# Eight mixer groups written out, in place of one group and a loop over seven

## The chip, the cores and the metric

The kernel runs on one core of one Trainium2 chip. The metric is the device time of one execution in microseconds (us); smaller is better. Three executions of the kernel before took 1715.86, 1718.26 and 1727.48 us.

## The reference

One layer on an input x of 4 x 256 tokens (1024 tokens) with 512 features, in f32. It normalizes x to xn and adds two branches to x.

- The mixer (a Mamba-2 layer with 128 heads of 64, state size 128, 8 groups of 16 heads, a causal convolution with 4 taps):

```python
proj = einsum('bsd,ed->bse', xn, in_proj_w)            # gate 8192 | hBC 8192 + 2*8*128 | dt 128
hBC  = silu(causal_conv(hBC) + conv_b)                  # -> hs, B, C
dt   = clip(softplus(dt + dt_bias), 0, 100)
Y    = Y_diag + Y_off + hs * D                          # chunked scan with exp of cumulated dt*A
g    = Y * silu(gate)
gg   = g * rsqrt(mean(g*g over the group's 1024) + eps) # one factor per token and group
out  = einsum('bsi,oi->bso', gg * norm_w, out_proj_w)
```

- The feed-forward branch: three ternary-weight products, (xn Wg) * (xn Wu), then Wd, inner size 1376.

## The kernel before, in words

There are two blocks. `prologue` normalizes x, computes dt and the decays (written to DRAM) and does the whole feed-forward branch; its last matmuls overlap with nothing of the mixer, whose first projection starts at 162.84 us of the trace. The rest of the time is `mixer`.

`mixer` works group by group, G = 8 groups. A group has 18 weight tiles of 128 rows (B, C, and eight pairs of x and gate), each projected for two halves of the tokens: 36 *quarter* steps, t = 0 to 35 (`QUARTERS`). A quarter of TensorE (L784 to L794) is 12 matmuls of 128x512: four slices of the features, three times, since each f32 product is made of a high and a low part (hi*hi, hi*lo, lo*hi). Around the projection, each engine's program does, in a fixed order written by hand in its `group(g, new, late)`, the other work of the quarter:

- TensorE (PE): the output projection of an eighth of tokens (`project_out`, six matmuls, L851 to L855), the scan's product `y_of` (L805, L809), the transpose of x (L820), B times C (`b_c`, L830, L831), the sum of squares (L862).
- ScalarE (ACT): the first tap of the convolution (L924), tanh, exponentials of the decays (L939 to L949), the high part of gated outputs (L960) and of weights (L897).
- VectorE (DVE): the other three taps (L1017), silu (L1037), the gate product (`gate_y`, L1065 and L1069), collection of output banks (L1097, L1100), and in the quarters 17 to 24 of a group `add_group` of the group before (L1113), which adds that group's output into `acc`.
- GpSimd (POOL): low parts of the weights (L1175) and of gated outputs (L1194), decays times B and C (L1185), the sum of squares (L1200).
- SyncE (SP) issues all loads: a weight tile (L739), output weights, rows of the decays (L750).

Work on a unit of group g starts in the quarters of g and ends in the first 20 quarters of group g + 1, so a call of `group` holds new work of g and late work of g - 1. `unit_at`, `out_at` say which. On each engine the program calls `group(0, True, False)` in the open, then runs `group(g, True, True)` as the body of a hardware loop `Fori(1, G)` whose counter g is a register (L769, L886, L1003, L1166, L1224), then `group(G, False, True)`, the tail, in the open again. The engines are in step through semaphores that only count up: a wait is on a count such as `g * QUARTERS + t - 2`. In the loop that count is worked out in registers ahead of the wait (in the trace: ALU_OP and FUSED_REGOPS of the sequencer), and addresses in DRAM and the slices of `c_tok`, `dt_tok` and `d0_tok` are formed from the register. In group 0 and in the tail they are constants.

Each of the five loops takes its branch back six times (after groups 1 to 6) and falls through once, after group 7. A *seam* below is the passage from quarter 35 of a group to quarter 0 of the next. Group 0 to group 1 is a seam without a branch.

Of the kernel before, what the change touches and what calls it, by code (L numbers as in the profile page):

```python
# [43 lines left out]
B, S, HID = 4, 256, 512  # L44
# [602 lines left out]
def mixer(nc, ps, xn_hi, xn_lo, acc, c_tok, dt_tok, d0_tok, mask, ident, ones1, w_raw, w_hi, w_lo, par,  # L647
          s_wraw, s_whi, s_wlo, w_in, w_out, decays, out):
    with ExitStack() as ctx:
# [67 lines left out]

        def bc_bank(g, b):

            return OUT_BANKS[1] if isinstance(g, int) and b % 2 else BANK_BC  # L720

        def conv(g, c):

            if isinstance(g, int) and g == 0 and c < TT:
                return acc_g[:, c, :]
            return cv[:, c % 2, :]

# [5 lines left out]
        with nc.Block() as block:  # L733
            @block.sync
            def _(sp):
                def load_tile(g, a):

                    wait(sp, s_wlo, g * TILES + a - 1)
                    sp.dma_start(w_raw[:, a % 2, :], w_in[g * TILES + a]).then_inc(s_wraw[a % 2], 16)  # L739

                def load_out(g, p):

                    wait(sp, s_wolo, g * 4 + p)
                    sp.dma_start(wo_raw[:, :, :], w_out[g * 4 + p]).then_inc(s_woraw, 16)

                def load_rows(g, u):

                    wait(sp, s_exp, g * 2 * UNITS + 2 * (u - 1))
                    n = u % 2
                    sp.dma_start(c_row[:, u % 2, :, :],  # L750
                                 decays[g, u // 2, :, n * HT:(n + 1) * HT].partition_broadcast(P)
                                 ).then_inc(s_row[u % 2], 16)

                def group(g, late):

                    for a in range(TILES):
                        if a >= 6:
                            load_rows(g, a - 6)
                        elif a < 4 and late:
                            load_rows(g - 1, a + 12)  # L760
                        if late or a >= 4:
                            load_tile(g, a)
                        if a in (6, 10, 14):
                            load_out(g, (a - 6) // 4)
                        if a == 0 and late:
                            load_out(g - 1, 3)

                group(0, False)
                with sp.Fori(1, G) as g:  # L769
                    group(g, True)  # L770
                load_rows(G - 1, 12)

                load_tile(G, 0)
                load_out(G - 1, 3)
                for u in range(13, UNITS):
                    load_rows(G - 1, u)
                for t in range(TT):
                    sp.wait_ge(s_add, (G - 1) * TT + t + 1)
                    sp.dma_start(out[t * P:(t + 1) * P, :], acc[:, t, :]).then_inc(s_out, 16)
                sp.wait_ge(s_out, 16 * TT)  # L780

            @block.tensor
            def _(pe):
# [39 lines left out]
                def b_c(g, b):  # L823

                    if b % 2 == 0:
                        pe.wait_ge(s_silu, g * CONVS + (3 if b == 0 else 4))

                    wait(pe, s_mask, b - 1 if isinstance(g, int) else g * B + b)
                    bank, c = bc_bank(g, b), b * S
                    pe.matmul(ps[:, bank, 0:S], bs[:, c:c + P], cs[:, c:c + S], start=True, stop=True)  # L830
                    pe.matmul(ps[:, bank, S:S + P], bs[:, c + P:c + S], cs[:, c + P:c + S],  # L831
                              start=True, stop=True).then_inc(s_bc, 1)
# [50 lines left out]
                            b_c(g, t - 5)  # L883

                group(0, True, False)
                with pe.Fori(1, G) as g:  # L886
                    group(g, True, True)
                group(G, False, True)

# [1 line left out]
            def _(act):  # L891
# [26 lines left out]
                def first_tap(g, t):  # L918
                    tile, _, c = kind(t)
                    act.wait_ge(s_whi, g * TILES + tile + 1)  # L920
                    act.wait_ge(s_proj, g * QUARTERS + t + 1)
                    if not (isinstance(g, int) and c < TT + 2):
                        act.wait_ge(s_silu, g * CONVS + c - 1)
                    act.activation(conv(g, c), ps[:, t % 3, :], ACT.Identity,  # L924
                                   bias=par[:, tile, 4:5], scale=par[:, tile, 3:4]).then_inc(s_conv, 1)
# [74 lines left out]
                            decay(g - at[0], at[1], 0)  # L1000

                group(0, True, False)
                with act.Fori(1, G) as g:  # L1003
                    group(g, True, True)
                group(G, False, True)

# [1 line left out]
            def _(dve):  # L1008
# [107 lines left out]
                def slices(g):  # L1116

                    wait(dve, s_exp, g * 2 * UNITS)
                    wait(dve, s_xdt, g * UNITS)
                    if isinstance(g, int):  # L1120
                        heads = slice(g * HG, (g + 1) * HG)
                    else:
                        heads = bass.ds(g * HG, HG)
                    dve.tensor_copy(c_g[:, :, :], c_tok[:, :, heads]).then_inc(s_slices, 1)
                    dve.tensor_copy(dt_g[:, :, :], dt_tok[:, :, heads]).then_inc(s_slices, 1)
                    dve.tensor_copy(d0_g[:, :, :], d0_tok[:, :, heads]).then_inc(s_slices, 1)
# [36 lines left out]
                                split_out(g - (p == 3), p)  # L1163

                group(0, True, False)
                with dve.Fori(1, G) as g:  # L1166
                    group(g, True, True)
                group(G, False, True)
                add_group(G - 1, TT - 1)
# [1 line left out]
            @block.gpsimd  # L1171
            def _(pool):
                def split_tile(g, a):
                    pool.wait_ge(s_whi, g * TILES + a + 1)
                    pool.tensor_tensor(w_lo[:, a % 2, :, :],  # L1175
                                       w_raw[:, a % 2, 0:HID].rearrange("p (k f) -> p k f", k=KC),
                                       w_hi[:, a % 2, :, :].bitcast(F32), ALU.subtract).then_inc(s_wlo, 1)

                def times_b_c(g, u):
                    n = u % 2  # L1180
                    pool.wait_ge(s_mask, g * B + (2 if n == 0 else 4))
                    for b in range(2):
                        pool.wait_ge(s_exp, g * 2 * UNITS + 2 * u + b + 1)
                        v = dec[:, u % 2, 2 * b:2 * b + 2, :, :].rearrange("p e c l -> p e (c l)")
                        pool.tensor_tensor(v, v, cb[:, 2 * n + b, :, :].rearrange("p c l -> p (c l)")  # L1185
                                           .unsqueeze(1).to_broadcast([P, 2, 3 * P]),
                                           ALU.mult).then_inc(s_m, 1)

                def gated(g, u):
                    j, n = u // 2, u % 2  # L1190
                    p = j // 2
                    span = slice(n * HT, (n + 1) * HT)
                    pool.wait_ge(s_ghi, g * UNITS + u + 1)
                    pool.tensor_tensor(g_lo[:, p % 2, j % 2, span], zs[:, j % 2, span],  # L1194
                                       g_hi[:, p % 2, j % 2, span].bitcast(F32), ALU.subtract).then_inc(s_glo, 1)
                    if u >= 2:
                        pool.wait_ge(s_sq, g * UNITS + u + 1)
                        if u >= 4:
                            pool.wait_ge(s_ssq, g * 14 + u - 3)
                        pool.tensor_tensor(ssq[:, span], ssq[:, span], xs[:, j % 2, span], ALU.add).then_inc(s_ssq, 1)  # L1200

                def norm_factor(g):

                    pool.wait_ge(s_half, 1)
                    pool.wait_ge(s_mean, g + 1)
                    pool.tensor_tensor(rg[:, :], mean[:, :], half[:, :], ALU.pow).then_inc(s_r, 1)

                def group(g, new, late):
                    for t in range(QUARTERS if new else 20):

                        if new and t % 2 == 0 and (t > 0 or late):
                            split_tile(g, t // 2 + 1)
                        at = unit_at(t, 9)
                        if at and (late if at[0] else new):
                            times_b_c(g - at[0], at[1])
                        at = unit_at(t, 12)
                        if at and (late if at[0] else new):
                            gated(g - at[0], at[1])
                        if t == (9 if new else 11) and late:
                            norm_factor(g - 1)  # L1220

                pool.memset(half[:, :], -0.5).then_inc(s_half, 1)
                group(0, True, False)
                with pool.Fori(1, G) as g:  # L1224
                    group(g, True, True)
                group(G, False, True)

# [62 lines left out]
```

## Time and profile before

| | |
|---|---|
| three executions | 1715.86, 1718.26, 1727.48 us, median 1718.26 |
| the profiled execution | its span, first to last instruction, is 1721.8 us; no other time of its own is given |
| PE busy | 1636.4 us, 95% |
| DVE, ACT, POOL busy | 1276.4, 1175.6, 1063.3 us |
| granted TensorE clock, mean | 0.984 |
| DMA | 138.17 MB, mean 80 GB/s |

Busy times are sums over instructions; matmuls overlap in TensorE's pipeline, so a busy PE is not one at its peak, and a clock of 0.5 makes it busy for longer with the same work. "issue" is time in which an engine waited for nothing that the profile shows. All views are of one execution, in us from the span's start.

### The profile page before, as it was taken

What the parts mean: (1) busy time and instruction counts of PE and PEld (TensorE: products, weight loads), DVE (VectorE), ACT (ScalarE), POOL (GpSimd) and SP (SyncE); (2) the same over time, 40 slices, a digit from 0 to 9 for tenths busy, and PEclk for the clock granted to TensorE, in tenths of its full rate; (3) what the DMA queues carried; (4) which work ended last, traced back from release to release, by engine and by line L of the source; (5) the groups of instructions that cost most, each with busy time, mean ns of one, the idle gap of its engine ahead of it and who ended that gap; (6) DMA issues with size and microseconds to landing.
All of it is one profiled execution on the core that took longest, in us unless ns stands there. A gap on an engine that the chain in (4) does not pass through costs nothing.

```text
span 1721.8 us, 28726 instructions
## 1 busy us (share of the span) xinstructions
PE 1636.4 (95%) x8436; PEld 1266.3 (74%) x8436; DVE 1276.4 (74%) x1801; ACT 1175.6 (68%) x2876; POOL 1063.3 (62%) x686
## 2 busy tenths in 40 slices
PE   7999999999999999999999999999999999999997
PEld 5677777777677777677667777777677777777676
DVE  8953777768868687677867688677877687677876
ACT  5422797858776768758776777758775778757784
POOL 1800487747775667647675577647774577646685
PEclk9999999999999999999999999999999999999999
DMA  6000332222231213122231222222231222222221
GB/s 264 13 13 1 102 103 87 75 87 93 81 94 62 87 56 109 54 79 94 75 99 63 63 86 87 76 74 89 84 96 57 72 87 86 70 75 93 81 80 62
DMA packets 65620, 138.17 MB, mean 80 GB/s; under 512 B 5312, under 2 KB 5312, under 8 KB 65440
## 3 DMA queue, kind: packets, MB, share of 16 engines
q1 hardware_dynamic: 65440, 135.98, 24.4%
q8 instruction: 87, 1.43, 0.4%
q14 instruction: 93, 0.76, 0.1%
HBM read 133.34 MB, written 2.62 MB: 79 GB/s over the span
## 4 chain that ended last, share of the span: by engine, by line
PE 64%; DVE 15%; issue 5%; ACT 4%; POOL 2%; DVEq 1%; ACTq 0%; POOLq 0%
PE ps L791 37%; DVE acc L1113 6%; PE ps L805 5%; PE ps L855 5%; PE ps L854 5%; PE ps L853 5%; PE ps L820 2%; PE ps L809 2%; DVE cv L1017 2%; POOL ssq L1200 1%; DVE zs L1069 1%; ACT dec L939 1%; DVE ps L1065 1%; ACT cv L924 1%; PE ps L862 1%
## 5 line engine op out<-in xcount | busy, mean ns | idle before, releaser
L1185 POOL TENSOR_TENSOR dec<-dec,cb 128x768 f32<-128x768 f32 x256 | 491.5, 1920 | 265.9 <-ACT dec L949 264.8
L1017 DVE SCALAR_TENSOR_TENSOR cv<-ps,par,cv 128x510 f32<-128x510 f32 (+2 forms) x456 | 340.3, 746 | 180.5 <-ACT cv L924 169.8
L791 PE MATMUL ps<-xn_hi,w_hi 128*128 128x512 f32 x1152 | 347.5, 424 | 20.6 <-issue 19.5
L939 ACT ACTIVATE dec<-c_row,c_g 128x128 f32<-128x128 f32 x1024 | 324.6, 390 | 0.0
L791 PE MATMUL ps<-xn_lo,w_hi 128*128 128x512 f32 x1152 | 321.3, 401 | 0.0
L791 PE MATMUL ps<-xn_hi,w_lo 128*128 128x512 f32 x1152 | 318.8, 399 | 0.0
L1194 POOL TENSOR_TENSOR g_lo<-zs,g_hi 128x512 fp32r<-128x512 f32 x128 | 172.1, 1344 | 210.0 <-ACT g_hi L960 210.0
L791 PEld LDWEIGHTS ps<-xn_lo,w_hi 128*128 128x128 f32 x1152 | 220.9, 192 | 53.8
L791 PEld LDWEIGHTS ps<-xn_hi,w_lo 128*128 128x128 f32 x1152 | 219.6, 191 | 54.2
L791 PEld LDWEIGHTS ps<-xn_hi,w_hi 128*128 128x128 f32 x1152 | 200.2, 193 | 71.0 <-issue 39.5
L924 ACT ACTIVATE cv<-ps,par 128x512 f32<-128x512 f32 x152 | 117.5, 773 | 181.2 <-PE ps L791 155.9
L1175 POOL TENSOR_TENSOR w_lo<-w_raw,w_hi 128x512 fp32r<-128x512 f32 x143 | 205.6, 1438 | 48.4 <-ACT w_hi L897 48.4
L853 PE MATMUL ps<-wo_hi,g_hi 128*128 128x512 f32 x512 | 203.0, 397 | 0.0
L855 PE MATMUL ps<-wo_hi,g_lo 128*128 128x512 f32 x512 | 202.8, 396 | 0.0
L854 PE MATMUL ps<-wo_lo,g_hi 128*128 128x512 f32 x512 | 202.0, 394 | 0.0
L805 PE MATMUL ps<-dec,xdt 128*64 128x256 f32 x1024 | 163.2, 397 | 34.9 <-DVE zs L1069 32.4
L960 ACT ACTIVATE g_hi<-zs 128x512 fp32r<-128x512 f32 x128 | 80.3, 627 | 159.4 <-DVE zs L1069 159.2
L1037 DVE SCALAR_TENSOR_TENSOR xs<-th,cv 128x512 f32<-128x512 f32 x124 | 95.0, 766 | 115.5 <-POOL ssq L1200 115.5
L945 ACT ACTIVATE dec<-c_row,d_g 128x128 f32<-128x128 f32 x512 | 174.8, 390 | 0.0
L949 ACT ACTIVATE dec<-dec 128x512 f32<-128x512 f32 x256 | 158.5, 619 | 0.0
L1200 POOL TENSOR_TENSOR ssq<-ssq,xs 128x512 f32<-128x512 f32 x112 | 148.6, 1327 | 0.0
L1100 DVE TENSOR_TENSOR acc_g<-acc_g,ps 128x512 f32<-128x512 f32 x192 | 130.3, 679 | 7.9 <-PE ps L855 7.3
(142 smaller groups left out, 2417.5 us busy)
## 6 DMA issues: line engine op xcount, KB each, us to landing
c_row<-decays SPq DMA_DIRECT2D x128, 512.0 KB, 3.8
w_raw<-w_in SPq DMA_DIRECT2D x146, 260.0 KB, 2.7
wo_raw<-w_out SPq DMA_DIRECT2D x32, 513.0 KB, 3.7
raw_g<-w_gate SPq DMA_DIRECT2D x4, 688.0 KB, 10.3
raw_u<-w_up SPq DMA_DIRECT2D x4, 688.0 KB, 14.2
raw_d<-w_down SPq DMA_DIRECT2D x3, 768.0 KB, 18.0
acc<-x SPq DMA_DIRECT2D x4, 512.0 KB, 5.4
out<-acc SPq DMA_DIRECT2D x8, 256.0 KB, 2.0
```

Source lines behind the costliest of these rows:

```text
L791: mm = pe.matmul(ps[:, t % 3, :], w[:, tile % 2, k, :], v[:, k, n * HT:(n + 1) * HT], start=(w is w_hi and v is xn_hi and k == 0), stop=(w ...
L805: pe.matmul(y_bank[e * HP:(e + 1) * HP, b * S:(b + 1) * S], xdt[:, u % 2, 2 * b, e, :], dec[:, u % 2, 2 * b + e, 0:2, :], start=True, stop ...
L853: pe.matmul(ps[:, bank, :], a, wo_hi[:, p % 2, k, :], start=(k == 0), stop=False)
L854: pe.matmul(ps[:, bank, :], a, wo_lo[:, p % 2, k, :], start=False, stop=False)
L855: mm = pe.matmul(ps[:, bank, :], b, wo_hi[:, p % 2, k, :], start=False, stop=(k == 1))
L939: down = act.activation(dec[:, u % 2, 2 * b + e, 2 * z, :], c_row[:, u % 2, e, c:c + P], ACT.Relu, bias=c_g[:, t, h:h + 1], scale=-1.0)
L945: act.activation(dec[:, u % 2, 2 * b + e, 1, :], c_row[:, u % 2, e, b * S + P:(b + 1) * S], ACT.Exp, bias=d0_g[:, 2 * n + b, h:h + 1])
L1017: tap = dve.scalar_tensor_tensor(out=cur, in0=taps_view(ps[:, t % 3, :], 0, S - d), scalar=par[:, tile, 3 - d:4 - d], in1=cur, op0=ALU.mul ...
L1175: pool.tensor_tensor(w_lo[:, a % 2, :, :], w_raw[:, a % 2, 0:HID].rearrange("p (k f) -> p k f", k=KC), w_hi[:, a % 2, :, :].bitcast(F32), ...
L1185: pool.tensor_tensor(v, v, cb[:, 2 * n + b, :, :].rearrange("p c l -> p (c l)") .unsqueeze(1).to_broadcast([P, 2, 3 * P]), ALU.mult).then_ ...
L1194: pool.tensor_tensor(g_lo[:, p % 2, j % 2, span], zs[:, j % 2, span], g_hi[:, p % 2, j % 2, span].bitcast(F32), ALU.subtract).then_inc(s_g ...
L1200: pool.tensor_tensor(ssq[:, span], ssq[:, span], xs[:, j % 2, span], ALU.add).then_inc(s_ssq, 1)
```

## The change

On each of the five engines the loop over groups 1 to 7 becomes a Python loop, which writes the seven bodies out one after the other. g is then a number everywhere, so every count and every address is a constant, and there is no counter, no register arithmetic and no branch. Some tests asked whether g was a number in order to tell group 0 (its own banks, its own place for the convolution, two waits fewer) from the others; they now ask whether g is 0. The order of the instructions, their shapes, their buffers and the waits' counts are those of before.

```diff
-            return OUT_BANKS[1] if isinstance(g, int) and b % 2 else BANK_BC
+            return OUT_BANKS[1] if g == 0 and b % 2 else BANK_BC
...
-            if isinstance(g, int) and g == 0 and c < TT:
+            if g == 0 and c < TT:
...
                 group(0, False)
-                with sp.Fori(1, G) as g:
+                for g in range(1, G):
                     group(g, True)
...
-                    wait(pe, s_mask, b - 1 if isinstance(g, int) else g * B + b)
+                    wait(pe, s_mask, b - 1 if g == 0 else g * B + b)
...
                 group(0, True, False)
-                with pe.Fori(1, G) as g:
+                for g in range(1, G):
                     group(g, True, True)
                 group(G, False, True)
...
-                    if not (isinstance(g, int) and c < TT + 2):
+                    if not (g == 0 and c < TT + 2):
...
-                with act.Fori(1, G) as g:
+                for g in range(1, G):
...
-                    if isinstance(g, int):
-                        heads = slice(g * HG, (g + 1) * HG)
-                    else:
-                        heads = bass.ds(g * HG, HG)
+                    heads = slice(g * HG, (g + 1) * HG)
...
-                with dve.Fori(1, G) as g:
+                for g in range(1, G):
...
-                with pool.Fori(1, G) as g:
+                for g in range(1, G):
```

## Rows read from the trace of the kernel before

**Rows 1.** The page: span, and busy time of the engines (part 1)
```profile
span 1721.8 us, 28726 instructions
PE 1636.4 (95%) x8436; PEld 1266.3 (74%) x8436; DVE 1276.4 (74%) x1801; ACT 1175.6 (68%) x2876; POOL 1063.3 (62%) x686
```

**Rows 2.** The waits: engine line <- releaser: us in total, times, longest
```profile
PE ps L805 <- DVE zs L1069: 32.4, 22, 2.4
...
PE ps L791 <- issue: 19.5, 6, 4.0
```

**Rows 3.** Windows, quarter 35 and 0 at seven seams: length, busy (x count), clock, DMA
```profile
312.86:323.34 10.48, 10.48 (x60) 8.08 (x58) 5.15 (x8) 7.90 (x22) 7.83 (x5) 1.00 0.24 79
502.02:516.49 14.47, 12.03 (x59) 9.21 (x58) 5.53 (x9) 8.18 (x22) 8.70 (x6) 0.88 0.31 87
696.60:713.42 16.82, 12.87 (x59) 9.83 (x58) 5.16 (x8) 7.93 (x22) 7.82 (x5) 0.80 0.25 69
893.66:909.28 15.62, 11.84 (x60) 9.06 (x58) 5.18 (x8) 7.96 (x22) 7.82 (x5) 0.89 0.24 73
1087.97:1102.64 14.67, 12.06 (x59) 9.20 (x58) 5.53 (x9) 8.18 (x22) 8.69 (x6) 0.88 0.30 86
1282.90:1300.11 17.21, 13.23 (x60) 10.10 (x57) 5.42 (x9) 8.22 (x22) 7.81 (x5) 0.80 0.24 67
1480.33:1495.09 14.76, 12.07 (x60) 9.20 (x58) 5.18 (x8) 7.95 (x22) 7.83 (x5) 0.88 0.26 77
```

**Rows 4.** Timeline of PE over the seam after group 3
```profile
899.16 0.39 PE L809 MATMUL ps<-dec,xdt 128*64 128x128 f32 x4
903.33 2.07 PE L791 MATMUL ps<-xn_hi,w_hi 128*128 128x512 f32 x4 [3.79 <-issue]
...
909.28 1.18 PE L791 MATMUL ps<-xn_hi,w_hi 128*128 128x512 f32 x4
```

**Rows 5.** Line L886, the loop of PE: ns min/median/max
```profile
L886 PEldq COMPARE_BRANCH  x7: 83/3835/4942, 506.5 to 1680.0; - x7
```

**Rows 6.** Windows, quarters 1 to 22 of groups 1 and 7; 27 to 34 of 2
```profile
323.34:434.60 111.26, 110.23 (x588) 85.86 (x586) 86.67 (x125) 79.95 (x198) 68.92 (x44) 1.00 0.24 75
...
1495.09:1606.34 111.25, 110.23 (x588) 85.84 (x586) 86.64 (x125) 79.92 (x198) 68.88 (x44) 1.00 0.23 72
...
654.68:696.60 41.92, 41.92 (x228) 32.31 (x226) 31.46 (x45) 34.75 (x88) 34.03 (x22) 1.00 0.30 101
```

**Rows 7.** Windows, quarters 23 to 26, groups 0, 1, 2, 4, 7
```profile
250.00:270.97 20.97, 20.97 (x115) 16.15 (x114) 16.86 (x23) 16.02 (x41) 15.90 (x11) 1.00 0.31 103
434.60:460.11 25.51, 21.35 (x116) 16.10 (x114) 21.71 (x26) 15.66 (x41) 16.18 (x10) 1.00 0.26 83
627.75:654.68 26.93, 22.78 (x115) 16.93 (x114) 23.13 (x30) 17.10 (x45) 16.82 (x11) 0.94 0.24 79
...
1020.54:1046.05 25.51, 21.36 (x115) 16.11 (x113) 21.70 (x27) 15.67 (x41) 16.19 (x10) 1.00 0.26 83
...
1606.34:1633.42 27.08, 22.93 (x116) 17.12 (x113) 23.27 (x30) 17.24 (x45) 16.95 (x11) 0.94 0.24 79
```

**Rows 8.** DMA of instructions: packets, MB, share; whole span, 204 to 318.68, 502 to 516.5
```profile
q8 instruction: 87, 1.43, 0.4%
...
q8 instruction: 4, 0.07, 0.2%
...
q8 instruction: 3, 0.05, 1.5%
```

**Rows 9.** Timeline of DVE and PE at 843, line L803's sequencer, line L1113 (ns)
```profile
843.28 0.69 DVE L1069 TENSOR_TENSOR zs<-zs,ps 128x512 f32<-128x512 f32 x1
844.10 0.65 PE L805 MATMUL ps<-dec,xdt 128*64 128x256 f32 x4 [2.37 <-DVE zs L1069]
...
L803 PEldq ALU_OP  x9: 32/32/32, 796.2 to 844.1; - x9
...
L1113 DVE SCALAR_TENSOR_TENSOR acc<-acc_g,rg,acc x64: 739/1781/2412, 412.3 to 1718.6; 128x512 f32<-128x512 f32 x64
```

## The prediction

> **What bounds the kernel now.** I read the page first: TensorE is busy for 1636.4 of 1721.8 us [rows 1], so what the change can give lies in the 85 us in which it is not, or in stretches where it runs slowly. The waits say what those are. In the mixer the two large entries are 32.4 us in 22 waits of `y_of` for DVE's gate product, and 19.5 us in six waits that the profile calls issue, all at the projection L791 [rows 2]. Six is how often the loop branches back.
>
> Then I cut the mixer at the starts of quarters, where TensorE's own pattern repeats, and laid the groups beside each other. The reader should see four stretches. (a) Quarters 35 and 0, the seam: 10.48 us from group 0 to group 1, where no branch is taken, and 14.47 to 17.21 us at the six seams with a branch [rows 3]. (b) Quarters 1 to 22: 111.26 us in group 1, 111.25 in group 7, the five between alike, with 1.0 us of PE idle [rows 6]. (c) Quarters 23 to 26: 20.97 us in group 0, which has no late work there, 25.51 us in groups 1 and 4, about 27 us in the other five [rows 7]. (d) Quarters 27 to 34: 41.92 us, PE busy throughout [rows 6]. So the groups differ in (a) and in 1.5 us of (c), and in nothing else. The kernel is bound by TensorE in (b) and (d), by the chain through DVE in (c), and by the branch in (a).
>
> **The branch.** TensorE's compare-and-branch takes 83 ns where it falls through, and up to 4942 ns, median 3835, where it is taken [rows 5]. Most of that is not covered: after group 3 the last matmul before the branch starts at 899.16 and the next projection at 903.33, idle 3.79 us [rows 4]. Around the seam the chip fetches instructions: three packets of TensorE's queue in 14.5 us, against four in the 115 us of straight code of group 0 that begin at 204 us [rows 8]. I read this as the fetch of the loop's beginning, which no one asked for before the branch was decided. The Trainium skill states it in Runtime: NRT & Kernel Launch, section Instruction fetch mechanics: the fetch ahead is sequential only, and a taken branch to a place outside the two held pages waits for a DMA of the target. Here the trace agrees, 3.8 us at the median against 83 ns.
>
> **The pause costs twice.** After it the granted clock falls: over the seams it is 0.80 to 0.89 [rows 3], that is, for some microseconds TensorE runs at 1.2 instead of 2.4 GHz. Four projection matmuls start at 903.33 and take 2.07 us; the same four of the next quarter take 1.18 us at 909.28 [rows 4].
>
> **The change part by part.**
>
> 1. *The branches go.* The six seams with a branch sum to 14.47 + 16.82 + 15.62 + 14.67 + 17.21 + 14.76 = 93.55 us; six times the seam without one is 62.88. The difference, 30.7 us, is TensorE's own time, on the path without cover. 19.5 us of it is idle [rows 2], the other 11.2 is the clock. The seam from group 0 to 1 is the right model: there the code before and after is straight, the quarter's work is the same, and both sides take 10.48 us at full clock [rows 3]. ACT, DVE, POOL and SP lose their branches too; I count nothing for those, since they pause at the same moment, covered by TensorE's pause. Do they need the pause to catch up? Group 1 comes to its quarter 1 without one and takes the same 111.26 us as group 7, which comes with one [rows 6]. So nothing is late next.
>
> 2. *Registers in waits.* A sequencer's arithmetic is 32 ns on TensorE [rows 9] and is done while matmuls run: (b) has 588 matmuls in 111 us with 1.0 us of idle, and (d) none. Where an engine stands at one wait, and the next needs a register, the arithmetic is exposed: at 843.97 us DVE ends the gate product and TensorE starts at 844.10, 0.13 us later [rows 9]. Lower end: nothing, if the handoff alone takes that long. Upper end: 0.1 us at each of the 22 waits of `y_of` [rows 2], and as much again on DVE's, ACT's and POOL's steps of the same chains, 4.4 us. I take 1 us, near the lower end, because nearly all waits have their value ready in time.
>
> 3. *The slices.* Three copies per group on DVE with a constant offset, in (b), where TensorE sets the pace: nothing. SP's DMA issues with constant addresses: nothing as well, since they are ahead of ACT's use of the loads, and TensorE never stands in (d).
>
> 4. *The clock in (c).* In the five groups of 27 us the granted clock is 0.94 there; in the two of 25.5 it is 1.00 [rows 7]. The wait for DVE is the same in both, 2.4 us at its longest; whether the clock falls after it changes from group to group. DVE is late because `add_group` takes 1.8 us at the median, against 0.74 at the quickest [rows 9]; the change does not touch that. With the seams gone the groups fall elsewhere in time, and I cannot say which of them will see the clock fall. Between none of seven and all seven it is -7.5 to +3.0 us; I take five of seven, as now, so 0.
>
> 5. *Straight code must be fetched.* The seven bodies now come from seven places. The loop fetched its body each time too: 87 packets of q8 in all, one in 20 us of the span, against four in 115 us, one in 29, in group 0, which is straight code already [rows 8]. So traffic should not grow, and in group 0 TensorE keeps its full pace beside these fetches: 20.97 us busy of 20.97 [rows 7]. Cost 0.
>
> Sum: -30.7 - 1.0 = -31.7 us against the profiled execution, 1721.8 to 1690.1. That execution stands 3.5 us above the median of the three runs, within their spread; against 1718.26 the sum gives **1686.6 us**.
>
> **The rivals.**
>
> *A pause that is only moved, 1707 us.* If the other engines do need the six pauses, TensorE would wait elsewhere in the group for what is late, and only the clock's part, 11 us, comes back. For it: (c) shows DVE at its limit, and DVE shortened nothing. Against it: group 1, which had no pause before it, is not longer in (b) than group 7 nor in (c) than group 4, which had one [rows 6, 7]. 4 in 100.
>
> *Idle goes, the clock's loss stays, 1698 us.* Falls of the clock move into other stretches, in (c) above all: -19.5, -1, and 11 us not given back, less or more. Against it: (b), (d) and the straight seam never show a fall. 6 in 100.
>
> *A branch is cheap, 1718 us.* If the 19.5 us had another cause at the seam (a load, or a chain that closes there), it would remain. The Trainium skill, Advanced Engine Details and Errata, section Control Flow Timing, gives a compare-and-branch about 108 ns; by that the seven would be worth 0.8 us, 1717.5. This trace has 83 ns for the one that falls through, but a median of 3.8 us [rows 5], and the time before L791 is put down to no releaser. 2 in 100.
>
> *Straight code starves TensorE, slower.* In quarters with many short matmuls (`y_of`, the transposes) the code runs out faster than the fetch delivers it. Some 60 refills of q8 fall into the seven bodies (one in 20 us over 1350 us, less the seams'). If each stopped TensorE for 0.5 us, the gain would be gone; at 1 us each, a quarter of what the branch's fetch costs, the time is 1687 + 60 = 1747 us. For it: a fetch that is waited for costs 4 us here. Against it: group 0 is written out, has the short matmuls too, and never stops in (c) [rows 7]. By the same section on instruction fetch in the Trainium skill, crossing a block is mostly hidden; group 0 agrees. 3 in 100.
>
> **How the numbers follow.** The forecast has the remaining 85 in 100. Its own width: step 4 from -7.5 to +3, step 2 from +1 to -3.4, and the runs before, which spread from 2.4 below to 9.2 above their median. I take 1680 to 1696, which leaves out the rivals at 1698 and above and a little of both tails, less than 2 in 10 together. What this measurement can tell from no change is about 1%, 17 us. The forecast and the clock's rival are beyond that: faster by over 1% 0.93 (some of the moved pause falls here as well), within 1% 0.04, slower 0.03.
>
> **What the profile after would show.** The line for waits of L791 on issue is gone; the six windows of quarters 35 and 0 are 10.5 us each at clock 1.00; quarters 1 to 22 still take 111.3 us; quarters 23 to 26 take 25.5 or 27 us; the instruction packets of q8 stay near 80, with no idle time of TensorE beside them; the registers' operations are gone. I am wrong in step 1 if the seams stay above 10.5 us, in step 5 if short idle times on issue turn up every 20 us or so, and in the handling of the pauses if (b) or (c) grows.

## The result: 1692.4 us, and the profile after

The kernel after takes 1692.41 us, the median of four executions (1690.87 to 1695.09). The kernel before took 1720.05 us in the four measured with it (1715.86 to 1727.48), and 1721.15 us as the median of thirteen on another occasion (1713.09 to 1726.11). The ratio is 0.9834, with a 95% interval of 0.9804 to 0.9864. The forecast was 1686.6 us, range 1680 to 1696.

The page after, against [rows 1], and its instruction packets, against [rows 8]:

```profile
span 1691.4 us, 24938 instructions
PE 1626.4 (96%) x8436; PEld 1258.8 (74%) x8436; DVE 1276.6 (75%) x1801; ACT 1174.9 (69%) x2876; POOL 1068.1 (63%) x686
...
q8 instruction: 68, 1.11, 0.3%
```

The engines execute the same instructions, VectorE and ScalarE for the same time within 0.7 us, GpSimd for 4.8 us more; 3788 operations of the sequencers are gone (28726 less 24938). TensorE is busy for 10.0 us less with the same 8436 matmuls, which is the clock, and the rest of the 30.4 us by which the span shrank is idle time. The packets of q8 fell from 87 to 68: the branches had caused fetches that straight code does not make.

The waits of TensorE after, of the kinds of [rows 2]:

```profile
PE ps L805 <- DVE zs L1069: 29.3, 22, 2.1
PE ps L830 <- DVE cb L1077: 5.0, 7, 0.7
```

The entry of 19.5 us for L791 on issue has no successor; the 22 waits for DVE stay.

Quarters 35 and 0, cut as in [rows 3]; three of the seven seams:

```profile
312.67:323.14 10.47, 10.47 (x60) 8.07 (x57) 5.18 (x8) 7.92 (x22) 7.83 (x5) 1.00 0.28 84
502.11:512.58 10.47, 10.47 (x60) 8.07 (x57) 5.55 (x9) 8.17 (x22) 8.81 (x6) 1.00 0.33 101
...
1453.87:1464.34 10.47, 10.47 (x59) 8.07 (x58) 5.18 (x8) 7.92 (x22) 7.83 (x5) 1.00 0.29 82
```

All seven are 10.47 or 10.48 us at full clock. Their sum is 73.30 us; before it was 104.03. That alone is 30.73 us.

Quarters 1 to 22 of groups 1 and 7, as in [rows 6], then quarters 23 to 26 of groups 1, 2, 5 and 7, as in [rows 7]:

```profile
323.14:434.48 111.34, 110.28 (x588) 85.82 (x586) 86.44 (x124) 79.66 (x197) 69.54 (x44) 1.00 0.23 74
1464.34:1575.56 111.22, 110.23 (x588) 85.83 (x586) 86.70 (x125) 79.91 (x198) 69.46 (x44) 1.00 0.24 74
...
434.48:460.20 25.72, 22.63 (x116) 17.17 (x114) 21.87 (x27) 15.88 (x42) 16.17 (x10) 0.93 0.25 83
623.77:650.87 27.10, 22.91 (x115) 17.01 (x114) 23.24 (x30) 17.25 (x46) 16.88 (x11) 0.94 0.24 79
...
1195.77:1221.26 25.49, 21.32 (x116) 16.07 (x114) 21.61 (x27) 15.63 (x41) 16.20 (x10) 1.00 0.25 83
...
1575.56:1602.61 27.05, 22.89 (x115) 17.06 (x114) 23.19 (x30) 17.20 (x45) 16.85 (x11) 0.94 0.24 78
```

Neither stretch moved. Five of the seven groups take 27 us again, group 5 takes 25.49. In group 1 the clock falls too (0.93), after the first of its two long waits for the gate product. The slower matmuls take up time in which TensorE would have stood, since its second wait is 1.06 us where it is 2.14 in group 5, so this fall costs only 0.2 us:

```profile
454.10 0.65 PE L805 MATMUL ps<-dec,xdt 128*64 128x256 f32 x4 [1.06 <-DVE zs L1069]
...
1215.16 0.65 PE L805 MATMUL ps<-dec,xdt 128*64 128x256 f32 x4 [2.14 <-DVE zs L1069]
```

The whole account of the two spans, from these windows: seams -30.73; quarters 1 to 22, seven groups, 778.84 to 778.63, -0.21; quarters 23 to 26, 186.19 to 186.51, +0.32; quarters 27 to 34 of the seven groups, 293.42 in both; the first projection starts 0.20 us earlier; from the start of the last quarter to the end +0.41. The sum is -30.4, and 1721.8 to 1691.4 is -30.4.

One plain number was missing ahead of the prediction: the device time of an execution is 1.7 us above its span (the profiled execution after took 1693.08 us, its span is 1691.4).

### The profile page after: what moved, and what is told of

Its sections match the earlier page's. It is cut to its first block, busy times and chain, and to the rows that moved or that the text cites. A ratio compares the mean times of both kernels' runs of the same rounds, so it can differ in the third digit from the quotient of the medians.

```text
span 1691.4 us, 24938 instructions
## 1 busy us (share of the span) xinstructions
PE 1626.4 (96%) x8436; PEld 1258.8 (74%) x8436; DVE 1276.6 (75%) x1801; ACT 1174.9 (69%) x2876; POOL 1068.1 (63%) x686
## 4 chain that ended last, share of the span: by engine, by line
PE 58%; DVE 16%; ACT 6%; issue 5%; POOL 5%; DVEq 0%; ACTq 0%; POOLq 0%
PE ps L791 34%; PE ps L805 5%; DVE acc L1113 5%; PE ps L855 5%; PE ps L854 5%; PE ps L853 5%; DVE cv L1017 3%; PE ps L820 2%; DVE wo_lo L1084 2%; PE ps L809 2%; ACT dec L939 2%; ACT cv L924 1%; POOL ssq L1197 1%; POOL g_lo L1191 1%; DVE zs L1069 1%
## 5 line engine op out<-in xcount | busy, mean ns | idle before, releaser
L791 PE MATMUL ps<-xn_hi,w_hi 128*128 128x512 f32 x1152 | 344.8, 421 | 1.1 <-PEq L243 1.1
L791 PE MATMUL ps<-xn_lo,w_hi 128*128 128x512 f32 x1152 | 317.4, 397 | 0.0
L791 PE MATMUL ps<-xn_hi,w_lo 128*128 128x512 f32 x1152 | 315.9, 396 | 0.0
L791 PEld LDWEIGHTS ps<-xn_lo,w_hi 128*128 128x128 f32 x1152 | 218.1, 189 | 52.9
L791 PEld LDWEIGHTS ps<-xn_hi,w_lo 128*128 128x128 f32 x1152 | 217.3, 189 | 53.3
L791 PEld LDWEIGHTS ps<-xn_hi,w_hi 128*128 128x128 f32 x1152 | 198.8, 191 | 51.0 <-issue 21.8
L853 PE MATMUL ps<-wo_hi,g_hi 128*128 128x512 f32 x512 | 202.4, 395 | 1.4 <-DVE acc_g L1097 1.4
```

The costliest lines, as they stand in the source:

```text
L791: mm = pe.matmul(ps[:, t % 3, :], w[:, tile % 2, k, :], v[:, k, n * HT:(n + 1) * HT], start=(w is w_hi and v is xn_hi and k == 0), stop=(w ...
L853: pe.matmul(ps[:, bank, :], a, wo_hi[:, p % 2, k, :], start=(k == 0), stop=False)
```

## The experiments

The theory: what was paid for is TensorE's taken branch to a far place, a stop until the code there is fetched, and then the clock that falls because TensorE stood. Rivals: the registers in waits; the pause of any of the five engines; a cost of any branch; a pause that the other engines need.

### Only TensorE written out (pe_straight)

The loops of SP, ACT, DVE and POOL stay; the tests for group 0 ask for a number that is 0. This holds for the next three kernels too.

```diff
-                with pe.Fori(1, G) as g:
+                for g in range(1, G):
                     group(g, True, True)
```

> TensorE alone has its eight groups written out; SP, ACT, DVE and POOL keep their loops. Theory (only TensorE's own taken branch is on the path): the whole gain, 1691 to 1694 us, quarters 35 and 0 take 10.5 us at all seams and the other engines' branch pauses of about 3.5 us are covered, since what TensorE needs from them at the seam is due more than 4 us later. Rival (the pause of any engine holds all five): no gain, 1716 to 1722 us. Rival (registers in all engines' waits cost time): about 1700 to 1706, with quarters 1 to 22 as long as before.

Measured: 1690.92 us (1689.62 to 1693.06), ratio 0.9827 (0.9804 to 0.9851). The whole gain comes from one engine. In the timelines of DVE and ACT at the seam after group 1, the branches of these two are still there:

```profile
506.50 0.68 DVE L1100 TENSOR_TENSOR acc_g<-acc_g,ps 128x512 f32<-128x512 f32 x1
508.54 0.76 DVE L1065 SCALAR_TENSOR_TENSOR ps<-xs,par,ps 128x512 f32<-128x512 f32 x1 [1.35 <-issue]
...
508.54 0.21 ACT L895 ACTIVATE par<-w_raw 128x6 f32<-128x6 f32 x1 [1.73 <-issue]
```

and the window of TensorE's seam over that same pause:

```profile
500.82:511.29 10.47, 10.47 (x59) 8.07 (x58) 5.53 (x9) 8.19 (x22) 8.77 (x6) 1.00 0.26 92
```

DVE and ACT stand for 1.4 and 1.7 us here, and for 1.9 us at the most over the six seams, not for the 3.5 that were expected; TensorE does not notice. These pauses are real and covered. The record of VectorE's own branch does not show its pause:

```profile
L1166 DVEq COMPARE_BRANCH  x7: 55/62/63, 505.4 to 1647.6; - x7
```

Taken or not, it takes 55 to 63 ns. For this engine the stop has to be read from the idle time of its first instruction behind the branch. The kernel executes 27976 instructions, 3038 more than the kernel after, nearly all of them registers of four engines; its time is not longer. That rules out the rival of the five pauses and, for these four engines, the one of the registers.

### Only TensorE in a loop (pe_looped)

The same edit on SP, ACT, DVE and POOL, and not on TensorE. For DVE:

```diff
-                with dve.Fori(1, G) as g:
+                for g in range(1, G):
                     group(g, True, True)
```

> The reverse: only TensorE keeps its loop, the other four are written out. Theory: no gain but for some tenths of a us, 1717 to 1722 us, six seams of 14.5 to 17.2 us as before. Rival (registers or branches of the other engines carry the gain): 1692 to 1705 us.

Measured: 1720.21 us (1716.41 to 1725.95), ratio 1.0002 (0.9984 to 1.0020): no gain at all. Line L886, as in [rows 5], and then the windows of the first two seams with a branch:

```profile
L886 PEldq COMPARE_BRANCH  x7: 83/3819/4783, 506.5 to 1675.6; - x7
```

```profile
502.03:514.78 12.75, 10.52 (x59) 8.07 (x58) 5.75 (x10) 8.29 (x22) 8.98 (x6) 1.00 0.33 107
695.05:709.79 14.74, 12.06 (x59) 9.23 (x58) 5.16 (x8) 7.91 (x22) 7.80 (x5) 0.88 0.27 74
```

The branch costs as before. At the first of these seams the clock does not fall, so it shows the idle alone: 12.75 - 10.47 = 2.3 us.

### Loops of a single turn (one_turn)

On all five engines, here TensorE's:

```diff
-                with pe.Fori(1, G) as g:
-                    group(g, True, True)
+                for g1 in range(1, G):
+                    with pe.Fori(g1, g1 + 1) as g:
+                        group(g, True, True)
```

> Groups 1 to 7 are written out on all engines, each inside a hardware loop of a single turn: the counter stays a register, with its arithmetic ahead of waits and addresses, but every branch falls through. Theory (the taken branch is the cost, registers are nearly free): 1692 to 1695 us, seams of 10.5 to 10.7 us. Rival (the register arithmetic is the cost): 1715 us or more, with no gain at the seams or a longer quarters 1 to 22.

Measured: 1691.14 us (1690.07 to 1692.40), ratio 0.9825 (0.9801 to 0.9848). Line L888 of this kernel, the loop of TensorE:

```profile
L888 PEldq COMPARE_BRANCH  x7: 67/67/87, 506.5 to 1647.4; - x7
```

A branch that falls through costs nothing that shows: all seams are 10.47 or 10.48 us. But the experiment is weaker than its plan. It executes 25043 instructions, 105 more than the kernel after, so the register arithmetic that it was to keep is not in it; it seems that the counter of a single turn had become a constant. It tests the branch alone.

### Two groups in a body (two_bodies)

On all five engines, here TensorE's:

```diff
-                with pe.Fori(1, G) as g:
-                    group(g, True, True)
+                group(1, True, True)
+                with pe.Fori(1, 4) as h:
+                    group(h * 2, True, True)
+                    group(h * 2 + 1, True, True)
```

> Group 1 in the open, then a loop of three turns with two groups in its body (2 and 3, 4 and 5, 6 and 7), on all engines: two taken branches in place of six. Theory (cost goes by the number of taken branches, about 5.1 us each with the clock's part): two seams of 14.5 to 17.2 us and four of 10.5, 1702 us (1699 to 1705). Rival (a loop costs once, whatever its turns): 1715 to 1720. Rival (a longer body makes a branch dearer in proportion): two seams of over 20 us, 1712 or more.

Measured: 1703.01 us (1696.49 to 1703.51), ratio 0.9881 (0.9851 to 0.9912). The seams after groups 2, 3, 4 and 5; the second and the fourth have the branch:

```profile
695.11:705.58 10.47, 10.47 (x59) 8.07 (x58) 5.18 (x8) 7.83 (x22) 7.85 (x5) 1.00 0.29 80
885.80:900.12 14.32, 12.07 (x60) 9.20 (x58) 5.17 (x8) 7.95 (x22) 7.83 (x5) 0.88 0.25 80
1080.39:1090.86 10.47, 10.47 (x59) 8.07 (x58) 5.18 (x8) 7.83 (x22) 7.84 (x5) 1.00 0.28 80
1271.11:1285.60 14.49, 12.06 (x59) 9.23 (x58) 5.16 (x8) 7.93 (x22) 7.83 (x5) 0.88 0.26 79
```

The branch of TensorE, taken twice and then not:

```profile
L889 PEldq COMPARE_BRANCH  x3: 83/3376/3564, 890.3 to 1661.0; - x3
```

Only the seams with a taken branch cost, and a body of twice the length makes the branch no dearer (3.4 and 3.6 us). That the median came within 1 us of the 1702 expected is in part luck. The two seams are 3.9 and 4.0 us longer than straight ones, not 5.1 each, which makes 7.9 of the 10.1 us by which the span (1701.5 us) exceeds that of the kernel after. Another 1.6 us lie in quarters 23 to 26, where the clock fell in all seven groups. The four times are not close together either: three lie at 1702.84 to 1703.51, one at 1696.49 us. The seams after groups 2 and 4, inside the loop's body, have registers in TensorE's waits too (the kernel executes 28113 instructions) and take 10.47 us, so registers make no seam longer.

### A branch to a near place (short_loop)

```diff
                 for g in range(1, G):
+                    if g > 1:
+                        with pe.Fori(0, 2) as _:
+                            pe.wait_ge(s_mask, 1)
                     group(g, True, True)
```

> The kernel after, with a loop of two turns added on TensorE alone at each of the six seams; its body is one wait for a count that was reached long ago. So there are six taken branches on TensorE, as before the change, but each goes back over a few instructions only. Theory (it is the fetch of a far target that costs, not the branch): 1691 to 1696 us, seams of 10.5 to 11 us, the taken branch in 0.1 to 0.3 us. Rival (any taken branch empties what is fetched ahead): 1715 to 1722 us, seams of 14.5 to 17 us, the branch in 3 to 5 us.

Measured: 1691.00 us (1689.12 to 1693.62), ratio 0.9824 (0.9805 to 0.9843). Line L888, TensorE's short loop, six times taken and six times not; then the window of the seam after group 1; then the instruction packets on the page:

```profile
L888 PEldq COMPARE_BRANCH  x12: 76/142/227, 506.5 to 1458.7; - x12
```

```profile
501.95:512.43 10.48, 10.48 (x60) 8.08 (x58) 5.56 (x9) 8.18 (x22) 8.84 (x6) 1.00 0.29 92
```

```profile
q8 instruction: 68, 1.11, 0.3%
```

A taken branch over a few instructions is done in 0.23 us at the most, needs no packet more than straight code (68 in both), and lengthens no seam. So the branch is cheap, and the far target is what costs. The kernel before had 19 more packets for its six taken branches, pe_looped 18 more (86), and two_bodies 7 more (75) for its two: about three for each. One of them moves while the branch after group 1 lasts: between 506 and 511 us the kernel before has one packet of q8, the kernel after none. I read these packets as the fetch of the target.

By the Trainium skill, Runtime: NRT & Kernel Launch, section Instruction fetch mechanics, a taken branch whose target lies outside the two pages held must wait for a DMA of the target's page. The two kernels agree: 0.23 us for the near target, 3.8 at the median for the far one. The Trainium skill also gives about 108 ns for a compare-and-branch, in Advanced Engine Details and Errata, section Control Flow Timing. Here the measurements decide: 67 to 87 ns where it is not taken (one_turn), up to 227 ns where it is taken over a few instructions, and 3.8 us at the median, 4.9 at the most, to the start of the long body [rows 5].

### A pause at the seam without a branch (seam_wait)

```diff
                 for g in range(1, G):
+                    if g > 1:
+                        pe.wait_ge(s_g, (g - 1) * UNITS + 13)
                     group(g, True, True)
```

> The kernel after, with one more wait on TensorE at each of the six seams, for DVE's gate product of the unit before, which ends 1.7 us after TensorE would start in the trace of after. A pause at the seam without a branch. Theory (the clock falls because TensorE stands, whatever it waits for, and the other engines then have nothing to catch up): idle of 1.7 to 1.9 us at each seam, and some 1.4 us more at most of them for the clock, 6 x 1.8 + 4 to 9 = 15 to 20 us, 1707 to 1712 us. Rival (the clock's fall belongs to the branch or its fetch): 1703 to 1704 us, with clock 1.00 over the seams. Rival (other engines gain from a pause): quarters 23 to 26 get shorter and the sum is under 1703.

Measured: 1707.31 us (1705.99 to 1709.04), ratio 0.9922 (0.9905 to 0.9939), 14.9 us above the kernel after. Its timeline at the first of these seams, and the windows of the first three:

```profile
510.60 2.07 PE L791 MATMUL ps<-xn_hi,w_hi 128*128 128x512 f32 x4 [2.14 <-DVE zs L1071]
```

```profile
502.57:516.74 14.17, 12.03 (x59) 9.20 (x58) 5.54 (x9) 8.16 (x22) 8.76 (x6) 0.88 0.28 84
695.32:709.73 14.41, 12.10 (x60) 9.21 (x57) 6.08 (x11) 8.70 (x22) 8.91 (x6) 0.88 0.26 87
889.86:902.05 12.19, 10.54 (x60) 8.07 (x57) 5.18 (x8) 7.92 (x22) 7.80 (x5) 1.00 0.29 87
```

After an ordinary wait the first four matmuls take the same 2.07 us as after the branch [rows 4]. So the fall needs no branch. It came at three of the six seams, after groups 1, 2 and 5, where the window is 3.7 to 3.9 us longer; at the other three the wait cost its idle time alone, 1.7 us each. The stops were not alike. Where the clock fell TensorE had stood for 2.14, 2.31 and 2.14 us, at the other three for 1.65 us each, as at the seam after group 3:

```profile
897.39 1.20 PE L791 MATMUL ps<-xn_hi,w_hi 128*128 128x512 f32 x4 [1.65 <-DVE zs L1071]
```

The longer stops follow the groups whose quarters 23 to 26 took 25.5 to 25.7 us; in groups 3, 4 and 6 these quarters took 27.0 to 27.1 us, and VectorE was 0.5 to 0.7 us nearer to being ready at the seam. Length alone does not decide, though: in pe_looped a stop of 2.23 us passed without a fall.

The six seams cost 16.5 us, inside the 15 to 20 that were expected: 11.5 us of idle time and 1.6 us for the clock at each of three seams. The time rose by 14.9 us only, because quarters 23 to 26 sum to 183.33 us against 186.51 in the kernel after. That is the clock: three groups take 27 us here, five there. The groups in which it did not fall take 25.47 to 25.52 us, against 25.49, so no engine used the pause to catch up.

### The adds apart, straight and looped (spread_adds, looped_spread)

```diff
-                        if new and late and t in (17, 19, 21, 23):
-                            add_group(g - 1, t - 17)
-                            add_group(g - 1, t - 16)
+                        if new and late and t in (10, 11, 12, 13, 14, 15, 17, 19):
+                            add_group(g - 1, (10, 11, 12, 13, 14, 15, 17, 19).index(t))
```

> The kernel after, with the eight add_group of VectorE at one in each of the quarters 10 to 15, 17 and 19, instead of two in each of 17, 19, 21 and 23. This tests what bounds quarters 20 to 26 and asks for a faster kernel. Theory (DVE's 1.8 us adds pile up ahead of the gate products that y_of waits for): the idle of some 4.5 us a group in front of y_of shrinks to under 1 us and the clock's falls after it go, 1655 to 1672 us. Rival (the same chain is held by ACT and GpSimd, and DVE's adds only fill gaps): within 3 us of 1692. Rival (moved adds delay DVE's taps in quarters 10 to 15 and TensorE waits there instead): 1685 to 1700, with quarters 10 to 19 longer than after's.

> The kernel before, with its loops, and add_group spread as in spread_adds. Does the gain of the straight code stand by itself, or does it need the late stage of DVE? Theory (the two are apart: the seam is TensorE's fetch, quarters 20 to 26 are DVE's chain): 1664.5 + 30, 1692 to 1697 us, six seams of 14.5 to 17.2 us, the other quarters as in spread_adds. Rival (DVE catches up in the branch's pause, so part of the two gains is the same): 1665 to 1685 us.

Measured: spread_adds 1664.49 us (1664.40 to 1665.92), ratio to the kernel before 0.9672 (0.9656 to 0.9688). It beats both kernels, by 56.7 and 27.9 us. looped_spread, the same edit in the kernel before, takes 1694.65 us (1692.81 to 1695.92), ratio 0.9845 (0.9827 to 0.9864). TensorE's waits in group 2 of spread_adds, then quarters 20 to 26 of groups 1 and 2:

```profile
PE ps L805 <- DVE zs L1069: 2.2, 2, 1.7
```

```profile
420.18:456.25 36.07, 36.07 (x192) 28.02 (x191) 28.61 (x40) 31.10 (x81) 28.47 (x19) 1.00 0.26 84
606.64:642.72 36.08, 36.08 (x192) 28.03 (x191) 28.61 (x40) 31.11 (x81) 28.50 (x19) 1.00 0.26 85
```

In the kernel after, quarters 20 to 26 took 40.63 to 42.23 us. Now TensorE never stands in them and the clock stays at 1.00; quarters 1 to 19 pay 1.9 us for it (98.02 against 96.08). The straight code is worth 30.2 us with the adds apart (1694.65 to 1664.49) and 28.7 us without (1721.15 to 1692.41): the two gains add up and have separate causes.

### The last two adds a quarter earlier (adds_early)

Against spread_adds (the same list in the line below it changes too):

```diff
-                        if new and late and t in (10, 11, 12, 13, 14, 15, 17, 19):
+                        if new and late and t in (10, 11, 12, 13, 14, 15, 16, 18):
```

> As spread_adds, with the last two add_group at quarters 16 and 18 in place of 17 and 19. In spread_adds TensorE still stands 0.5 us in quarter 17 and 1.7 us in quarter 19 of each group. Theory (those are DVE's adds of quarters 17 and 19 ahead of a gate product): the idle shrinks by 1 us or more a group, 1650 to 1658 us. Rival (quarters 16 and 18 have their own gate product, the stop moves a quarter ahead): within 3 us of 1664.5.

Measured: 1686.66 us (1685.10 to 1688.99), ratio 0.9799 (0.9780 to 0.9818), 22 us slower than spread_adds: both expectations missed. Quarters 1 to 19 did get shorter, 96.25 us in group 2 against 98.02, so the stops there went as the theory had it. Quarters 20 to 26 take 40.69 us against 36.08. The timeline of DVE there, then the wait of TensorE's transpose that follows:

```profile
610.81 2.24 DVE L1037 SCALAR_TENSOR_TENSOR xs<-th,cv 128x512 f32<-128x512 f32 x1 [3.51 <-POOL ssq L1196]
612.98 0.68 DVE L1100 TENSOR_TENSOR acc_g<-acc_g,ps 128x512 f32<-128x512 f32 x1
613.76 1.59 DVE L1113 SCALAR_TENSOR_TENSOR acc<-acc_g,rg,acc 128x512 f32<-128x512 f32 x1
615.28 0.68 DVE L1055 TENSOR_TENSOR xdt<-ps,dt_g 128x512 f32<-128x512 f32 x1
...
616.10 1.09 PE L820 MATMUL ps<-ident,xs 128*128 128x128 f32 x4 [3.07 <-DVE xdt L1055]
```

The add of quarter 18 now stands between the last output bank and `times_dt` (L1055), and the silu before it takes 2.24 us here, where in spread_adds it took 0.69. Which part of the stop is the add and which the slower silu was not separated, nor why the silu is slower. TensorE's transpose of the next unit waits 3.07 us for L1055, and the clock falls after it. The stop did move, but to another consumer, and grew. The expectation looked only at the gate product, not at what else is queued behind a quarter's add.

## Why the prediction was right, and where it was off

**Step 1, the branches**, -30.7 us forecast, -30.73 measured in the seams. Idle and clock went together; the reading of the far target as the cause is now shown by short_loop and pe_looped, where before it was argued. That nothing was late next, argued from group 1, is shown by the unchanged other stretches of the kernel after.

**Step 2, the registers**, was mis-sized: 1 us forecast, 0.2 us in quarters 1 to 22 and nothing in 23 to 26, where the groups without a fall take 25.49 us against 25.51. The arithmetic was exposed, as the prediction's upper end had it. In the kernel before, 0.12 to 0.13 us pass from the end of VectorE's gate product to TensorE's start at every long wait of `y_of` [rows 9]; in the kernel after 0.05 to 0.06 us, as here in group 5, where the product ends at 1215.10 and TensorE starts at 1215.16 us:

```profile
1214.41 0.69 DVE L1069 TENSOR_TENSOR zs<-zs,ps 128x512 f32<-128x512 f32 x1
```

It is TensorE's own registers: pe_straight has 0.05 to 0.06, pe_looped 0.12 to 0.13. But 0.07 us at 20 waits, 1.4 us in sum, became 0.2 us of time. In quarters 20 to 26 VectorE's chain sets the pace and is no faster, so TensorE, which starts sooner, waits longer further on: groups without a fall stand 4.15 us there before and 4.17 after, 0.26 of it in a wait for VectorE (L853 on `acc_g`) that was not there before. The step that was too large is the one from an exposed delay to time of the whole.

**Step 4, the clock in quarters 23 to 26**, was left at five falls of seven, for 0 us. Five groups of 27 us came, and a sixth fall, in group 1, that cost only 0.2 us; the sum is +0.3. This was luck in part: which groups see the fall did change, and in the kernels with other seams it came out between three groups of 27 us (seam_wait) and six (two_bodies).

**Step 5, the fetch of straight code**: cost 0, confirmed, with quarters of 10.47 us throughout. That the traffic would stay near 80 packets was wrong: it fell to 68, since about three packets at each seam were the branch's own.

**The level.** The forecast is 5.8 us below the median measured. 2.9 us of it is its base: I set the sum against the median of three runs, 1718.26, where thirteen give 1721.15, and took the profiled execution, with a device time of some 1723.5 by the 1.7 us between span and time, to stand 3.5 us above that median. Another 1.3 us is that the trace has 30.4 of the 31.7 us forecast. The rest, 1.6 us, lies within the spread of the runs, 4.2 us after. With no fall of the clock in the seven groups, as in spread_adds, three of four executions agree within 0.2 us.

**The rivals.** The moved pause (1707 us) is refuted by the kernel after, whose other stretches did not grow, and by looped_spread, where straight code is worth as much with VectorE's late stage gone; the cheap branch (1718 us) is half true, of near targets, 0.2 us, and false of this one; starvation by straight code did not show. The clock's loss that stays (1698 us) did not come: the falls elsewhere grew by one, for 0.2 us.

## What to carry to other kernels

In this kernel a hardware loop with a long body cost TensorE a stop at every turn. Count such a stop on the engine that bounds the kernel, from the idle time of its first instruction behind the branch, and write out that engine alone if code size matters. TensorE's branch has the stop in its own duration, VectorE's has not. When a stop of TensorE goes, look for the lower clock after it and count that as well: here it was a third of the gain. And the neighbours of a moved instruction on an in-order engine include everything queued behind it, for all their consumers.

## What the runs showed that was not expected

- In seam_wait, stops of TensorE of 2.1 to 2.3 us at three seams were each followed by a fall of the clock to 1.2 GHz, which added 1.6 us of busy time each, and stops of 1.65 us at the other three by none. What separates them is not only the length: a stop of 2.23 us in pe_looped had no fall after it, and one of 2.02 us in group 1 of the kernel after had. With no stop longer than 1.7 us left in its groups, spread_adds has a mean clock of 0.998.
- A fall of the clock is not always lost time. Where TensorE has to wait for VectorE soon after, the slower matmuls fill that wait, as in group 1 of the kernel after (1.3 us more busy time, 0.2 us longer).
- DVE's and ACT's own stops at the seam are 1.4 to 1.9 us when TensorE's branch is gone (pe_straight, 9.5 and 10.1 us in six each); in the kernel before they were up to 3.0 and 3.1 us. That the engines' fetches delay each other would fit; no run here separates it from other causes.
- VectorE's add of two tiles in SBUF takes 0.74 us alone and up to 2.4 us [rows 9]. In every case of the kernel before in which it took over 1.7 us, an instruction of GpSimd ran beside it; in the tail, with none beside, all eight took 0.74 us. The engine's code is the same each time; what exactly the two share was not tested.
